# v transposed by DMA from SBUF to SBUF, in place of TensorE products with the identity

### What does this kernel compute?

```python
# x: (4, 4096, 2048); ln = (x - mean) / sqrt(var + eps)
e   = ln(x) @ (Wr + Wc) + bias      # upper triangular: Wr[i,j] = w0[i]*dv0**(j-i), Wc[i,j] = w1[j]*dv1**(j-i)
y   = x + ln(e)
v   = ln(y)
h   = silu(v @ w_gate) * (v @ w_up)           # (.., 8192)
hs  = keep the 2 largest |h| of every 4 neighbours, others 0
out = y + ln(hs @ w_down)
```

### What was edited?

For each tile, the 16 TensorE products with the identity (`transposes`) and the two ScalarE copies out of PSUM (`copy_v`) are gone. The sync queue issues one transposing DMA instead, from `vst` into the tile's columns of `vT`, after the tile's `store_y` and ahead of the next `load_x`. The transfers are kept one behind the other by `d_vt`. The writer of `vst` waits for the previous tile's transfer, and the first slot of a group for its four. The plan gives VectorE and ScalarE their steps without the copies and takes 10 us for a transfer. The identity is no longer loaded.

```diff
-            i = nxt[TR]
-            if i < NT and ready(i, TR) + (LATE if qp else 0.5) <= t and (free or not has_v):
-                tp = give(ten, qp, i, TR, t)
-            elif free and has_v:
+            if free and has_v:
...
+                if k == V2:
+                    end[i, CV] = ta + VT
+                    nxt[CV] = i + 1
...
+            def transpose_v(i):
+
+                y.wait_ge(s_vst, i + 1)
+                if i == 2 * NG:
+
+                    y.wait_ge(s_gu, LAST[NWP + 1] + 1)
+                if i == 3 * NG:
+                    y.wait_ge(s_gu, LAST[NWP + 2] + 1)
+                    y.wait_ge(d_y[3], 16)
+                if i:
+                    y.wait_ge(d_vt, 16 * i)
+                y.dma_start_transpose(
+                    out=vT.rearrange("p (g k r) -> p g k r", g=NG, k=KT)[
+                        :, i // 4, :, (i % 4) * 128:(i % 4) * 128 + 128],
+                    in_=vst[:, :]).then_inc(d_vt, 16)
...
             for i in range(3):
                 store_y(i)
+                transpose_v(i)
                 load_x(i + 4)
             store_y(3)
+            transpose_v(3)
...
-                    for i in range(4, NT - 3):
+                    for i in range(4, NT):
                         if V_AT[i] == q:
-                            load_x(i + 3)
+                            transpose_v(i)
+                            if i + 3 < NT:
+                                load_x(i + 3)
...
-                    for i, _ in TEN[q]:
-                        transposes(i)
...
                     if sp == 0 and r == 0:
-                        t.wait_ge(s_vcp, 8 * (g + 1))
+                        t.wait_ge(d_vt, 64 * (g + 1))
...
                     if i:
-                        s.wait_ge(s_tr, 2 * i)
+                        s.wait_ge(d_vt, 16 * i)
                     s.activation(vst[:, :], x, AF.Identity, bias=by[:, c],
                                  scale=ry[:, c]).then_inc(s_vst, 1)
-                elif step == CV:
-                    copy_v(i)
```

More of the change, by code:

```diff
@@ L62 @@
 CHAIN = [C0, SC0, SC1, MW, MB, TT]
-ACTS = [CV, R2, V1, V2, F3, F2, F1]
+ACTS = [R2, V1, V2, F3, F2, F1]
 US = {C0: 2.4, SC0: 4.5, SC1: 4.5, MW: 2.4, MB: 2.4, TT: 2.5, YY: 2.7, F1: 2.6, F2: 3.3,
@@ L67 @@
 CHUNK, SILU, HMUL, MASK, LOAD = 6.93, 0.95, 0.75, 7.0, 12.0
-LATE = 5.0
+VT = 10.0
 def plan():
-    vec, sca, ten = ([[] for _ in range(NSLOT)] for _ in range(3))
+    vec, sca = ([[] for _ in range(NSLOT)] for _ in range(2))
     end, x_in, chunk, silu, hmul = {}, {i: 10.0 + 4.0 * i for i in range(4)}, {}, {}, {}
@@ L84, in ready @@
                 F3: max(at(i, F2), at(i - 1, SC1)), R2: at(i, TT), V1: at(i, YY),
-                V2: max(at(i, V1), at(i - 1, TR)), CV: at(i, TR),
-                TR: max(at(i, V2), at(i - 1, CV)),
+                V2: max(at(i, V1), at(i - 1, CV)), CV: 1e9,
                 C0: max(at(i, F3), at(i - 1, TT)),
@@ L137, in plan @@
                 tv += 0.1
-    return vec, sca, ten
+    return vec, sca
 def x_buf(i):
@@ L147 @@
 X_NEXT = {X_PREV[i]: i for i in X_PREV}
-VEC, SCA, TEN = plan()
+VEC, SCA = plan()
 Y_AT = {i: q for q in range(NSLOT) for i, k in VEC[q] if k == YY}
 V_AT = {i: q for q in range(NSLOT) for i, k in SCA[q] if k == V2}
-for _g in range(NG):
-    assert all(any(i == j for _q in range(4 * K0 * _g + 1) for j, _ in TEN[_q])
-               for i in range(4 * _g, 4 * _g + 4)), _g
 NSC = 8
@@ L178, in build_core @@
     cpk_d = nc.dram_tensor("cpk", [128, 8], F32, kind="ExternalInput").ap()
-    eye_d = nc.dram_tensor("eye", [128, 128], BF16, kind="ExternalInput").ap()
     out_d = nc.dram_tensor("out", [R, D], F32, kind="ExternalOutput").ap()
@@ L190, in build_core @@
         dvc = A("dvc", [128, 2], F32).ap()
-        eye = A("eye_s", [128, 128], BF16).ap()
         st6z = A("st6z", [128, 4 * 24], F32).ap()
@@ L260, in build_core @@
         ps = [nc.alloc_psum_tensor(f"ps{i}", [128, 512], F32).ap() for i in range(8)]
-        tp = [ps[i].bitcast(BF16) for i in range(2)]
         gp = [ps[2 + 2 * i] for i in range(3)]
@@ L268, in build_core @@
         d_c = sem("d_c")
-        d_eye = sem("d_eye")
         d_c0 = sem("d_c0")
@@ L290, in build_core @@
         s_vst = sem("s_vst")
-        s_tr = sem("s_tr")
-        s_vcp = sem("s_vcp")
+        d_vt = sem("d_vt")
         s_gu = sem("s_gu")
@@ L336, in _ @@
             load_x(1)
-            y.dma_start(out=eye[:, :], in_=eye_d[:, :]).then_inc(d_eye, 16)
             load_x(2)
             load_x(3)
+            def transpose_v(i):
[11 more added lines that the diff above has]
+                    in_=vst[:, :]).then_inc(d_vt, 16)
             def store_h(u):
@@ L496, in _ @@
         def _(t):
[L497 to L508, removed]
             for u in range(NU):
@@ L542, in down @@
                         t.wait_ge(s_zc, 8 * (b - 1) + 2 * rt + q + 1)
-                    elif rt == 0:
-                        t.wait_ge(s_vcp, 2 * NT)
-                    elif q == 0:
+                    elif rt and q == 0:
                         t.wait_ge(s_silu, NSLOT - 3 + rt)
@@ L873 @@
     cpk[:, C09] = 0.9
-    eye = np.eye(128, dtype=ml_dtypes.bfloat16)
     nc = build_core()
@@ L880 @@
             "x": x[c * R:(c + 1) * R], "gu": gu, "wd": wdn, "w0b": w0b,
-            "w1b": w1b, "bb": bbh, "dv": dv, "cpk": cpk, "eye": eye,
+            "w1b": w1b, "bb": bbh, "dv": dv, "cpk": cpk,
         })
```

### What did one profiled run look like?

How to read it: one execution, slowest core, us unless ns; L and a number is a source line. 1 busy time by engine, 2 the same in 40 slices (tenths; PEclk the granted TensorE clock), 3 DMA queues, 4 the chain that set the end, 5 groups by cost and what they waited for, 6 DMA issues and landing times.

```text
span 2838.2 us, 31002 instructions; the slowest of 8 cores (2823.7 to 2838.2 us)
## 1 busy us (share of the span) xinstructions
PE 2678.2 (94%) x12544; PEld 1219.5 (43%) x12544; DVE 945.9 (33%) x1058; ACT 574.2 (20%) x814; POOL 194.9 (7%) x374
## 2 busy tenths in 40 slices
PE   0399989999999999999999999999999999999997
PEld 0144434444444444444444444444444444444443
DVE  6988977323233232323323232331002001001002
ACT  5787765300000000000000000000002001001002
POOL 1011111111110110110100100000000000000000
PEclk9999999999999999999999999999999999999999
DMA  9699999999995945836737648226657557656632
GB/s 179 147 191 196 196 199 190 177 178 174 174 164 90 134 65 85 115 71 97 98 74 108 84 73 121 60 104 223 237 222 267 193 211 271 227 200 250 233 148 89
DMA packets 85885, 448.23 MB, mean 158 GB/s; under 512 B 9456, under 2 KB 9456, under 8 KB 69488
## 3 DMA queue, kind: packets, MB, share of 16 engines
q0 software_dynamic: 53280, 210.26, 47.3%
q1 hardware_dynamic: 32464, 235.98, 23.1%
HBM read 556.83 MB, written 100.66 MB: 232 GB/s over the span
## 4 chain that ended last, share of the span: by engine, by line
PE 86%; DMA 5%; ACT 3%; DVE 3%; issue 2%; ACTq 0%; POOL 0%; SPq 0%; DVEq 0%; POOLq 0%
PE ps L549 31%; PE ps L526 27%; PE ps L529 27%; DMA wpk<-gu 5%; ACT junk L711 1%; DVE S L605 1%; ACT junk L709 0%; DMA xt<-x 0%; DMA dvb<-dv 0%; DVE S L616 0%; DVE S L612 0%; DVE S L593 0%; DVE S L599 0%; DVE xt L627 0%; ACT sg L797 0%
## 5 line engine op out<-in xcount | busy, mean ns | idle before, releaser
L526 PE MATMUL ps<-vT,wpk 128*128 128x512 bf16 x4096 | 1555.3, 380 | 26.8 <-DMA wpk<-gu 17.6
L529 PE MATMUL ps<-vT,wpk 128*128 128x512 bf16 x4096 | 1555.1, 380 | 0.0
L549 PE MATMUL ps<-wdb,hsb 128*128 128x512 bf16 x4096 | 884.2, 379 | 0.0
L526 PEld LDWEIGHTS ps<-vT,wpk 128*128 128x128 bf16 x4096 | 401.4, 98 | 516.5 <-issue 38.1
L549 PEld LDWEIGHTS ps<-wdb,hsb 128*128 128x128 bf16 x4096 | 400.8, 98 | 483.3
L529 PEld LDWEIGHTS ps<-vT,wpk 128*128 128x128 bf16 x4096 | 401.3, 98 | 481.5 <-issue 3.0
L642 DVE TENSOR_TENSOR h<-sg,ps 128x512 bf16<-128x512 f32 x256 | 175.9, 687 | 1011.0 <-ACT sg L797 1008.9
L797 ACT ACTIVATE sg<-ps 128x512 f32<-128x512 f32 x256 | 152.8, 597 | 1341.9 <-PE ps L529 1341.6
L843 DVE BATCH_NORM_STATS2 st6z<-zb 128x6 f32<-128x512 f32 x64 | 43.2, 690 | 691.9 <-ACT zb L825 691.8
L449 POOL DMA_DIRECT2D wpk<-gu x272 | 143.8, 533 | 1627.2 <-PE ps L529 1545.7
L825 ACT COPY zb<-ps 128x512 f32<-128x512 f32 x64 | 37.0, 583 | 715.3 <-PE ps L549 715.3
(11 more groups left out here) (56 smaller groups left out, 731.4 us busy)
## 6 DMA issues: line engine op xcount, KB each, us to landing
wpk<-gu POOLq DMA_DIRECT2D x272, 512.0 KB, 28.9
wdb<-wdc SPq DMA_DIRECT2D x64, 2048.0 KB, 8.2
hsd<-h SPq DMA_DIRECT2D x64, 512.0 KB, 9.9
wdc<-wd POOLq DMA_DIRECT2D x64, 512.0 KB, 33.3
hsb<-hsd SPq DMA_DIRECT2D x32, 1024.0 KB, 11.1
xt<-x SPq DMA_DIRECT2D x16, 1024.0 KB, 13.0
yd<-xt SPq DMA_DIRECT2D x16, 1024.0 KB, 11.0
yb<-yd POOLq DMA_DIRECT2D x16, 1024.0 KB, 19.1
```

The lines of the kernel that those rows point to most:

```text
L526: t.matmul(gp[q % 3], wp[:, 256 * k:256 * k + 128], mv, start=(k == 0), stop=(k == KT - 1), skip_group_check=True)
L529: mm = t.matmul(pp[q % 3], wp[:, 256 * k + 128:256 * k + 256], mv, start=(k == 0), stop=(k == KT - 1), skip_group_check=True)
L549: mm = t.matmul(z, hsb[sc][:, c * G + rt * 128:c * G + rt * 128 + 128], wdb[n % NWB][:, c * HD + q * 512:c * HD + q * 512 + 512], start=(s ...
```

### What were the times without the change?

| | |
|---|---|
| median of the timed runs | 2847.74 us |
| lowest of the timed runs | 2843.76 us |
| the profiled execution's own time | 2839.82 us |
| its span, slowest core | 2838.2 us |
| spans of the 8 cores | 2823.7 to 2838.2 us |
| TensorE busy | 2678.2 us, 94% of the span |
| VectorE / ScalarE busy | 945.9 / 574.2 us |
| share of TensorE in the chain that ended last | 86% |
| share of waits for weight chunks in that chain | 5% |
| DMA: weight chunks and casts (software queue) | 210.26 MB, 47.3% of 16 engines' span |
| DMA: all else of size (hardware queue) | 235.98 MB, 23.1% of 16 engines' span |

### Did it help?

Slower: a run takes 5.5% more time than it did.

The changed kernel takes 3008.67 us at the median of its four executions, against 2845.75 us for the four of the kernel before, timed beside it. In some executions, of either kernel, the cores of one die or of both ran at a lower granted clock (here one of each, 3235.13 and 3368.16 us), and all ratios leave these out. The ratio is 1.0551, with a 95% interval of 1.051 to 1.0592: slower by 5.5%, about 157 us. The profiled execution has a span of 2995.7 us on its slowest core, 157.5 us more than the 2838.2 us of before; the other cores end at 2954.8 to 2985.1 us.

What follows compares the result with a forecast made beforehand. TensorE was taken as the bound after the start, with DMA engines only just keeping up with weight chunks while tiles flow. Start 7 + transfers 36 - TensorE's relief 5 = +38 us, 2886 us, between 2840 and 2950 us.

Steps and rivals of the forecast that it cites:

- What bounds the stage: While tiles flow (260 to 510 us), DMA engines only just keep up with weight chunks: share 1.03 at 192 GB/s.
- The price of a transfer: Twelve transfers beside the slots, 3.5 us of DMA time each, 42 us, less what prefetched chunks absorb: 36 us slower.
- The start: TensorE's start waits for the fourth tile's transfer, 10 to 13 us instead of 5.0: 5 to 8 us later, say 7.
- What TensorE gained: 16 products a tile removed, 1.86 us each tile; twelve tiles beside the slots give at most 22 us, about 5 counted.
- The way to the dearer end: If a transfer costs 8 us of all engines, the sum is near +95 us, time 2943 us; no separate chance given.

### Why was the prediction wrong?

The main cause: a transposing DMA transfer that shares the 16 DMA engines with the casting weight loads takes up to 47.4 us, and the next tile waits for it. With a plain contiguous copy of the same bytes in its place (v is then not transposed) the kernel took 2843.91 us, as fast as before; with the transposing transfer but seven eighths of the weight loads beside the slots taken out, it took 14.9 us more than the kernel before in the same form, instead of about 157 us more.

- **What bounds the stage.** The forecast read from the windows that the DMA engines have nothing to spare while tiles are made. That was a wrong reading. With 16 plain transfers of 512 KB, twelve of them beside the slots, the kernel lost nothing, and the rate in 260 to 510 us rose from 192 to 211 GB/s at the same DMA share of 1.03. That share says that packets were in work, not that no more bytes fit.
- **The price of a transfer.** This is the step that failed. It was priced by its bytes, 3.5 us of all engines, twelve times, less what prefetched chunks absorb, 36 us in sum, to be paid as delayed weight chunks. TensorE's wait for chunks hardly moved, from 17.6 to 18.9 us. What counted was how long a transfer takes to land beside other traffic. TensorE's idle time from its first slot to 810 us grew by 131 us, from 24.5 to 155.6, and that is the wait for VectorE's product h, which rose from 1.8 to 136.7 us. Behind that is the tile's chain: x load, steps, vst, transfer. The next x load stood behind the transfer in the sync queue (ScalarE, whose result the product needs, waited 196.6 us for x). With the x load put ahead of it, the slowest cores were no faster, because then the single vst buffer waited (190.9 us); the cores of one die ended some 45 us earlier, with the vst buffer still waiting (145.2 us on one of them). A tile took 46.5 us instead of 33.5.
- **The start.** Forecast 5 to 8 us later than 126.0, from the landing of an h store (10.7 us). The slowest core started 22.6 us later, at 148.6, but the eight cores of that execution started anywhere from 127.1 to 149.3 us; where two of them came near the forecast (6.5 and 8.8 us later), that was luck. The fourth transfer, on which the forecast stood, was short: 4.7 us, no more than the 5.0 us that it replaced, and with the plain contiguous copy (2.9 us) the slots began 3.2 us earlier than before. What cost time was the first transfer. On the slowest core it held the sync queue for 19.2 us and landed after 43.4, amid the preloading of weights, and the x load of tile 4, issued behind it, landed after another 27.5 us, so the steps of the next tiles, which the program interleaves, came late too. On the three cores that started at 127.1 to 128.3 us the first transfer landed after 20.8 to 21.6 us.
- **What TensorE gained.** At most 22 us were forecast, 1.86 us for each of twelve tiles, and about 5 us were counted. The 1.86 us were read before the first slot; beside the slots the products of a tile took 1.06 us, 12.7 us for the twelve tiles and 20.1 us for all sixteen. TensorE's busy time fell by only 2.6 us, so its other matmuls were busy 17.5 us longer. With the pauses came a lower clock, 0.89 of full speed in the mean from 148.5 to 810 us against 1.00: the matmuls right after a pause took up to 635 ns, against 380 at the median.
- **The way to the dearer end.** The forecast's case of 8 us of all engines for a transfer (2943 us) was too cheap as well, and the range ended at 2950 us.
- **Two parts of the dearness.** With a plain copy cut into the same 256-byte pieces the time was 2931.66 us, 3.0% over the kernel before, so by this ratio and the 5.5% of the changed kernel about 84 us come with small packets and the remaining 73 us or so with the transposing form. That packets of two queues take turns, so that 2064 small ones wait behind weight packets of 3.6 KB (4.84 MB in 1338), would fit the longest transfers of that copy: 55.2 us with 2256 of theirs passing, 33.8 us with 1338, 4.2 us with none. It doesn't fit the contiguous copy as well, whose 144 packets saw some 370 of theirs pass in 9.8 us, and it was not tested by itself. The Trainium skill, "DMA: Bandwidth & Descriptors", section "Queues, rings and completion order", says that each DMA engine goes round the queues that have work and drains one packet at a time. The long transfers of the copy in pieces agree with that if the page's packet, which can hold several descriptors, is here one piece; no run shows that it is. Why the transposing form slows the traffic beside it as well, to 97 to 155 GB/s in the nine transfers of over 20 us, was not isolated. The Trainium skill, "Advanced Engine Details and Errata", section "X-Bar Transpose (TRN2)", says that "TRN2 transpose DMAs are as fast as regular DMAs", at 350 to 400 GB/s. Here one took 4.7 us alone for 0.52 MB (112 GB/s with its latency; 2.9 us and 181 GB/s for the plain contiguous copy) and up to 47.4 us in company (10.8 us for the plain contiguous copy). The measurement decides.

### What carries over to other kernels?

Price a DMA transfer on a critical chain by how long it takes to land beside the traffic that is there, and look at its number of packets and its form: for the same bytes, sixteen landings add up to 148 us in 144 packets each, 349 us in 2064, and 432 us in the 2080 of the transposing form. The medians (9.7, 11.8 and 26.1 us) hide the cost of the second, whose seven landings of over 20 us hold up the tiles. Before moving work from an engine with a few microseconds to spare onto the DMA queues, try a plain copy of the same size in its place, once contiguous and once in the same pieces; the pair tells whether it is bytes, packets or the form that will cost. A transfer that guards a single buffer, or stands ahead of an input load in an in-order queue, hands all of its spread on to the next tile.

### What did the runs show of the hardware that was not expected?

- A transposing transfer of 512 KB landed in 4.3 to 4.7 us with nothing else in flight. Beside the full weight loads it took 7.7 to 47.4 us, over 20 us in nine of fifteen.
- While it and the weight loads were in flight together for over 20 us, the DMA engines moved 97 to 155 GB/s; beside a plain copy in nearly the same number of packets they moved 180 to 206 GB/s.
- Issuing it held the sync queue for 1.7 to 21.8 us (median 9.6), against 0.47 us for the contiguous copy and 0.61 us for the one in pieces. With most of the weight loads taken out the median was 2.0 us, and the one hold of 21.3 us left was that of the first transfer, which still met them. So the hold grows with the traffic beside it.
- The DMA share stayed near 1 (1.03, 1.03 and 1.08) whether 211, 192 or 156 GB/s were moved.
